# A three-layer hybrid (Mamba, MoE, Griffin, MoE): the Mamba prologue reordered, one gather for each MoE tile, Griffin's transposes moved

**Profile.** The page is one execution under the profiler, slowest core; times in us unless marked ns, Lnnn a source line. Parts: engine busy times, 40 slices in busy tenths (PEclk is TensorE's granted clock), DMA queues, the critical chain, the costliest instruction groups (busy, mean ns, idle before and its releaser), DMA issues. The chain is left out here.

```text
span 833.1 us, 12647 instructions
## 1 busy us (share of the span) xinstructions
PE 727.1 (87%) x3204; PEld 535.8 (64%) x3205; DVE 456.8 (55%) x1259; ACT 363.5 (44%) x764; POOL 366.7 (44%) x538
## 2 busy tenths in 40 slices
PE   3679888898988899799947889999999999999993
PEld 3567667676766565465625678878787776566662
DVE  4634767867786763343324565575666455543432
ACT  2384577778775331113105356446635542111110
POOL 2133456666766644345533321443342133545452
PEclk8777989999999999999989899999999999999998
DMA  7593266976211114622231000000000001222221
GB/s 220 185 280 117 99 200 174 256 197 181 81 45 62 40 65 150 147 71 57 73 98 46 0 1 1 14 13 13 1 14 13 8 27 38 71 64 70 64 71 43
DMA packets 51647, 70.14 MB, mean 84 GB/s; under 512 B 11208, under 2 KB 39504, under 8 KB 51600
## 3 DMA queue, kind: packets, MB, share of 16 engines
q1 hardware_dynamic: 43296, 47.58, 19.5%
q0 software_dynamic: 7776, 21.49, 8.8%
q10 hardware_dynamic: 528, 0.52, 0.2%
HBM read 42.71 MB, written 26.87 MB: 84 GB/s over the span
## 5 line engine op out<-in xcount | busy, mean ns | idle before, releaser
L1927 PE MATMUL b<-arena 128*128 128x256 f32 x384 | 86.7, 381 | 6.0 <-ACT arena L2055 6.0
L1621 PE MATMUL b<-down,shared 128*128 x336 | 82.4, 389 | 6.0 <-issue 3.1
L1632 ACT ACTIVATE shared<-b 128x512 f32<-128x512 f32 x42 | 25.1, 596 | 137.2 <-PE b L1594 137.2
L1927 PEld LDWEIGHTS b<-arena 128*128 128x128 f32 x384 | 71.5, 189 | 17.5 <-ACT arena L2055 5.7
L1594 PE MATMUL b<-gate,shared 128*128 x168 | 80.1, 599 | 2.8 <-ACT shared L1627 1.2
L1681 POOL DMA_INDIRECT shared<-slots_in,row_now_again x42 | 40.6, 966 | 90.2 <-DVE shared L1669 88.4
L1594 PE MATMUL b<-up,shared 128*128 x168 | 79.0, 593 | 0.0
L1621 PEld LDWEIGHTS b<-down,shared 128*128 128x128 f32 x336 | 61.8, 193 | 17.1 <-issue 10.2
L1088 DVE SCALAR_TENSOR_TENSOR b<-arena,b 128x256 f32<-128x256 f32 x144 | 59.8, 481 | 8.9 <-ACT b L885 8.7
L1675 POOL DMA_INDIRECT shared<-slots_in,row_now x46 | 45.6, 992 | 38.1 <-DVE row_now L1641 17.1
L1654 DVE TENSOR_TENSOR shared<-shared,b 128x512 f32<-128x512 f32 x42 | 28.8, 686 | 53.7 <-PE b L1594 47.2
(11 more groups left out here) (305 smaller groups left out, 1577.8 us busy)
## 6 DMA issues: line engine op xcount, KB each, us to landing
slots_in<-zeros SPq DMA_DIRECT2D x16, 1040.0 KB, 9.9
down<-csd SPq DMA_DIRECT2D x16, 512.0 KB, 4.6
gate<-in_L_ffn_gate_w_dram SPq DMA_DIRECT2D x1, 4096.0 KB, 14.4
up<-in_L_ffn_up_w_dram SPq DMA_DIRECT2D x1, 4096.0 KB, 16.5
down<-in_L_ffn_down_w_dram SPq DMA_DIRECT2D x1, 3072.0 KB, 15.3
x<-x SPq DMA_DIRECT2D x8, 256.0 KB, 4.6
x<-in_L_attn_a_u_dram SPq DMA_DIRECT2D x3, 512.0 KB, 4.8
arena<-in_L_attn_b_up_W_dram SPq DMA_DIRECT2D x2, 768.0 KB, 9.2
```

Of the source, the lines that this page charges most:

```text
L1621: last = pe.matmul(b_y[:, 0:D], hT[:, k, :], w["down"][:, bass.ds(ex, 1), k, :].rearrange("p a f -> p (a f)"), start=(k == 0), stop=(k == ...
L1632: act.activation(sg[:, :], b_gate[:, :], ACT.Silu).then_inc(sg_done, 1)
L1927: last = pe.matmul(up_banks[f % 3][:, half * ST:(half + 1) * ST], w[name][:, k, f * P:(f + 1) * P], x1nT[:, k, :], start=(k == 0), stop=(k ...
```

**Starting point.**

| what | value |
|---|---|
| median of three runs | 840.41 us |
| profiled execution, its own time | 835.01 us |
| its span | 833.1 us |
| PE busy | 727.1 us (87%) |
| DVE, ACT, POOL busy | 456.8, 363.5, 366.7 us |
| PE busy and granted clock, 20 to 40 us | 14.05 of 20 us, 0.75 |
| the same, 40 to 60 us | 14.44 of 20 us, 0.77 |
| the same, 60 to 80 us | 17.93 of 20 us, 0.72 |
| the same, 540 to 600 us (Griffin) | 56.93 of 60 us, 1.00 |
| the same, 720 to 780 us (second MoE) | 59.34 of 60 us, 1.00 |

**Computes.**

```python
x = x + mamba(layernorm(x))     # 8 heads of 64, state 128
x = x + moe(layernorm(x))       # 8 experts, 256 -> 512 -> 256
x = x + griffin(layernorm(x))   # RG-LRU, then a gated MLP 256 -> 768 -> 256
x = x + moe(layernorm(x))

# mamba
zxbcdt = u @ W_in.T
z, xBC, dt = split(zxbcdt)
xBC = silu(causal_conv4(xBC) + conv_b)          # x, B, C
dt = softplus(dt + dt_bias); A = -exp(A_log)
dA_cs = cumsum(dt * A)
L = exp(tril(dA_cs_i - dA_cs_j))
y = ((C @ B.T) * L * dt) @ x + (C @ state) * exp(dA_cs) + Dp * x
yg = y * silu(z)
out = (yg * rsqrt(mean(yg*yg) + eps) * norm_w) @ W_out.T

# griffin, the part around the moved transposes
x1 = left * right @ out_W + out_b + x
x1n = rmsnorm(x1, norm2_w)
out = gelu(x1n @ up1_W + up1_b) * (x1n @ up2_W + up2_b) @ down_W + down_b + x1

# moe
e = argmax(x @ router_w); p = max(sigmoid(x @ router_w))
out = p * ((silu(x @ gate_w[e]) * (x @ up_w[e])) @ down_w[e])
```

**Patch.**

1. Mamba's prologue. `pe_setup` no longer waits for the copies of W_out; ScalarE makes them in `act_wout`, behind the first two copies of transposed x, and `a_bank` uses two other PSUM banks. The last group of W_in is copied by ScalarE instead of VectorE. `pe_dt` now makes the dt products of one step (two tiles) and is called between other pieces; the last one is in the first slot. The sums and their transpose come ahead of the transposes of step 2 and of the third xbc group. VectorE computes the statistics of tiles 12 to 15 ahead of dt. The loads of x come earlier among the small ones.
2. MoE. The second gather is gone. ScalarE copies each fetched tile through three buffers (`row_a`, `row_b`, `row_c`), one copy for each stage, and the tile's end reads the last. `pool_load` waits for the first of these copies.
3. Griffin. The transposes of x1n stand ahead of `pe_left` where there is both an earlier and a later step, and the wait for their copy stands behind it. ScalarE's copy of the first MoE tile stands in the last step's body.

```diff
@@ -624,10 +624,9 @@
                                      wout_raw[:, r, ib * P:(ib + 1) * P], ident[:, :])
             t.then_inc(wout_ps, 1)
         pe.wait_ge(win_done, 6)
-        pe.wait_ge(wout_done, 4)
 
     def a_bank(s):
-        return b[7] if s == 1 else b[0]
+        return b[5] if s == 1 else b[6]
 
     def pe_A(pe, s):
         pe.wait_ge(xn_done, at(s, 2))
@@ -654,14 +653,19 @@
     def xbc_bank(s, g):
         return b[4] if (s, g) == (0, 2) else b[1 + g % 2]
 
-    def pe_dt(pe, k):
+    def pe_dt(pe, s):
+
+        k = batch_of(2 * s)
         t0, t1 = BATCH[k]
-        pe.wait_ge(xnT_done, after(t1 // 2))
-        for t in range(t0, t1):
+        if k and 2 * s == t0:
+            pe.wait_ge(wout_done, 4)
+        pe.wait_ge(xnT_done, after(s + 1))
+        for t in (2 * s, 2 * s + 1):
             for kd in range(KD):
                 last = pe.matmul(chain_bank[k][:, (t - t0) * NH:(t - t0 + 1) * NH], xnT[:, kd, t * P:(t + 1) * P],
                                  winT[:, kd, DT0:DPROJ], start=(kd == 0), stop=(kd == KD - 1))
-        last.then_inc(dt_ps, 1)
+        if 2 * s + 2 == t1:
+            last.then_inc(dt_ps, 1)
 
     def pe_cums(pe, k):
@@ -754,23 +758,28 @@
         pe_A(pe, 0)
         pe_A(pe, 1)
         pe_dt(pe, 0)
+        pe_dt(pe, 1)
         pe_xbc(pe, 0, 0)
         pe_xbc(pe, 0, 1)
+        pe_cums(pe, 0)
+        pe_csT(pe, 0)
         pe_A(pe, 2)
         pe_xbc(pe, 0, 2)
-        pe_cums(pe, 0)
-        pe_csT(pe, 0)
         pe_A(pe, 3)
+        pe_dt(pe, 2)
         pe_A(pe, 4)
+        pe_dt(pe, 3)
         pe_A(pe, 5)
+        pe_dt(pe, 4)
         pe_xt(pe, 0, 0)
         pe_cb(pe, 0, 0)
         pe_A(pe, 6)
+        pe_dt(pe, 5)
         pe_z(pe, 0, 0)
         pe_xbc(pe, 1, 0)
         pe_A(pe, 7)
+        pe_dt(pe, 6)
         pe_xbc(pe, 1, 1)
-        pe_dt(pe, 1)
 
     def pe_slot(pe, s, t):
         n, more = s + 1, 2 * s + t + 1 < NT
@@ -778,6 +787,8 @@
         following = (s, 1) if t == 0 else (n, 0)
         pe_yd(pe, s, t)
         pe_yoff(pe, s, t)
+        if t == 0 and s == 0:
+            pe_dt(pe, NS - 1)
         if more:
             pe_xt(pe, *following)
             pe_cb(pe, *following)
@@ -849,9 +860,11 @@
 
 
     def act_setup(act):
-        for i in (0, 2, 4):
+        for i in (0, 2, 4, 5):
             act.wait_ge(win_ps, i + 1)
             act_copy_win(act, i)
+
+    def act_wout(act):
         act.wait_ge(par_loaded, 16 * 6)
         act.activation(neg_a[:, :], neg_a[:, :], ACT.Exp).then_inc(par_done, 1)
         for g in range(2):
@@ -957,13 +970,14 @@
     def act_before(act):
         act_A(act, 0)
         act_A(act, 1)
+        act_wout(act)
         act_dt(act, 0)
         act_xbc(act, 0, 0)
         act_xbc(act, 0, 1)
-        act_A(act, 2)
         act_sums(act, 0)
         act_csT(act, 0)
         act_grow(act, 0)
+        act_A(act, 2)
         act_xbc(act, 0, 2)
         act_A(act, 3)
         act_A(act, 4)
@@ -1022,6 +1036,7 @@
         if s == 0:
             act_sums(act, 1)
         if n == NS:
+            M["act_keep"](act, 0)
             M["act_x"](act, 0)
         act_sq(act, s, 1)
         if s == 0:
@@ -1032,15 +1047,20 @@
             act_silu(act, n + 1, 0)
 
     def act_end(act):
-        x, silu = M["act_x"], M["act_silu"]
+        x, silu, keep, pass_on = (M["act_" + n] for n in "x silu keep pass_on".split())
         silu(act, 0)
+        M["act_second_row"](act)
         x(act, 1)
         R["act_rows"](act, NS - 1)
         silu(act, 1)
         for piece in R["act"]:
             piece(act, NS - 1)
+        keep(act, 2)
         for n in range(2, EARLY):
             x(act, n)
+            pass_on(act, n - 1)
+            if n + 1 < EARLY:
+                keep(act, n + 1)
             silu(act, n)
@@ -1050,7 +1070,7 @@
         v.wait_ge(part_done, 1)
         v.tensor_scalar(r["x"][:, :, ID], c["thresh"][:, :], c["part"][:, :], None, ALU.add).then_inc(part_done, 1)
         v.memset(xpre[:, :, 0:TAPS - 1], 0.0).then_inc(halo_done, 1)
-        for i in (1, 3, 5):
+        for i in (1, 3):
             v.wait_ge(win_ps, i + 1)
             v.tensor_copy(*win_group(i)).then_inc(win_done, 1)
@@ -1178,12 +1198,12 @@
         dve_xn(v, 1)
         dve_stats(v, 4, 8)
         dve_stats(v, 8, 12)
+        dve_stats(v, 12, 16)
         dve_par(v)
         dve_dt_head(v, 0)
         dve_dt(v, 0)
-        dve_stats(v, 12, 16)
+        dve_xn(v, 2)
         dve_conv(v, 0, 0)
-        dve_xn(v, 2)
         dve_conv(v, 0, 1)
         dve_xn(v, 3)
         dve_xn(v, 4)
...
@@ -1461,14 +1476,14 @@
 
     def later_loads(sp):
         load_x(sp, 1)
+        load_x(sp, 2)
         for dst, src in ((dt_bias, "dt_bias"), (neg_a, "A_log")):
             sp.dma_start(dst[:, :], a[src].partition_broadcast(P)).then_inc(par_loaded, 16)
         sp.dma_start(conv_w[:, :, :], a["conv_w"].rearrange("(r p) w -> p r w", p=P)).then_inc(par_loaded, 16)
+        load_x(sp, 3)
         for dst, src in ((conv_b, "conv_b"), (norm_w, "norm_w")):
             sp.dma_start(dst[:, :], a[src].rearrange("(r p) -> p r", p=P), allow_slow_non_contiguous=True).then_inc(par_loaded, 16)
-        load_x(sp, 2)
         sp.dma_start(d_skip[:, :], a["Dp"].partition_broadcast(P)).then_inc(par_loaded, 16)
-        load_x(sp, 3)
         load_router(sp)
         sp.dma_start(r["a_param"][:, :], a["a_param"].rearrange("(k p) -> p k", p=P), allow_slow_non_contiguous=True).then_inc(
             soft_loaded, 16)
...
@@ -1626,6 +1641,34 @@
         act.wait_ge(xT_ps, after(s + 1))
         act.activation(xT[:, :, :].rearrange("p k t -> p (k t)"), b_x[:, 0:D], ACT.Copy).then_inc(xT_done, 1)
 
+    def act_keep(act, s):
+
+        act.wait_ge(xin_loaded, s * 16 + 16)
+        act.wait_ge(kept_b, after(s))
+        act.activation(row_a[:, :], xin[:, :], ACT.Copy).then_inc(kept_a, 1)
+
+    def act_keep_b(act, s):
+        act.wait_ge(kept_a, after(s + 1))
+        act.wait_ge(kept_c, after(s))
+        act.activation(row_b[:, :], row_a[:, :], ACT.Copy).then_inc(kept_b, 1)
+
+    def act_keep_c(act, s):
+        act.wait_ge(kept_b, after(s + 1))
+        act.wait_ge(y_done, after(s * 2))
+        act.activation(row_c[:, :], row_b[:, :], ACT.Copy).then_inc(kept_c, 1)
+
+    def act_second_row(act):
+
+        act_keep_b(act, 0)
+        act_keep_c(act, 0)
+        act_keep(act, 1)
+        act_keep_b(act, 1)
+
+    def act_pass_on(act, s):
+
+        act_keep_c(act, s)
+        act_keep_b(act, s + 1)
+
     def act_silu(act, s):
         act.wait_ge(gu_ps, after(s * 2 + 1))
         act.wait_ge(h_done, after(s))
@@ -1644,9 +1687,6 @@
         dve_norm(v, s)
         dve_pick(v, s + 1)
 
-    def dve_pick_again(v, s):
-        v.tensor_copy(row_now_again[:, :], rows[:, bass.ds(s, 1)]).then_inc(picked_again, 1)
-
     def dve_h(v, s):
         v.wait_ge(sg_done, after(s + 1))
         v.wait_ge(gu_ps, after(s * 2 + 2))
@@ -1661,40 +1701,34 @@
     def dve_y(v, s):
 
         v.wait_ge(y_ps, after(s + 1))
-        v.wait_ge(xres_loaded, s * 16 + 16)
+        v.wait_ge(kept_c, after(s + 1))
         if not isinstance(s, int) or s:
             v.wait_ge(y_stored, s * 16)
-        v.tensor_copy(token[:, :], xres[:, ID:ID + 1]).then_inc(y_done, 1)
-        dve_pick_again(v, s + 1)
-        v.scalar_tensor_tensor(out=yout[:, :], in0=b_y[:, 0:D], scalar=xres[:, PROB:PROB + 1], in1=xres[:, 0:D],
+        v.tensor_copy(token[:, :], row_c[:, ID:ID + 1]).then_inc(y_done, 1)
+        v.scalar_tensor_tensor(out=yout[:, :], in0=b_y[:, 0:D], scalar=row_c[:, PROB:PROB + 1], in1=row_c[:, 0:D],
                                op0=ALU.mult, op1=ALU.add).then_inc(y_done, 1)
 
     def pool_load(g, s):
         g.wait_ge(xs_done, after(s))
+        wait_apart(g, waits_passed_g, kept_a, after(s))
         wait_apart(g, waits_passed_g, picked, after(s + 1))
         g.indirect_dma_start(xin[:, :], None, slots_in[:, :], bass.IndirectOffsetOnAxis(row_now[:, 0:1], 0)).then_inc(
             xin_loaded, 16)
 
-    def pool_load_again(g, s):
-        g.wait_ge(y_done, after(s * 2))
-        wait_apart(g, waits_passed_g, picked_again, after(s + 1))
-        g.indirect_dma_start(xres[:, :], None, slots_in[:, :], bass.IndirectOffsetOnAxis(row_now_again[:, 0:1], 0)).then_inc(
-            xres_loaded, 16)
-
     def pool_store(g, s):
         wait_apart(g, waits_passed_g, y_done, after(s * 2 + 2))
         g.indirect_dma_start(dst, bass.IndirectOffsetOnAxis(token[:, 0:1], 0), yout[:, :], None).then_inc(y_stored, 16)
 
     return {"pe_x": pe_x, "pe_gate": pe_gate, "pe_gate_up": pe_gate_up, "pe_up": pe_up, "pe_hT": pe_hT, "pe_down": pe_down,
             "act_x": act_x, "act_silu": act_silu, "dve_norm": dve_norm, "dve_pick": dve_pick, "dve_x": dve_x,
-            "dve_pick_again": dve_pick_again, "dve_h": dve_h, "dve_hT": dve_hT, "dve_y": dve_y, "pool_load": pool_load,
-            "pool_load_again": pool_load_again, "pool_store": pool_store, "sems": sems}
```

(56 more changed lines are left out.)

**Effect.** The kernel takes 807.57 us (median of four runs, 804.45 to 813.48) against 839.49 us before (four runs, 837.14 to 840.58).

A forecast was written before the change was run, and what follows sets the result against it. TensorE was taken to bound the kernel nearly everywhere (87% busy). From 840.4 us, 9 for Mamba's prologue and 4 for Griffin were taken off, with 0 for MoE, giving 827 us, 8 times in 10 between 820 and 835.

The forecast's parts named there:

- the three places: Mamba's prologue, counted as 9 us less; Griffin, 4 us less; MoE, 0.
- The start of the prologue: Mamba's prologue: first transposes of x wait 5.66 us for copies of W_out; could start at about 12 instead of 17.53.
- The sum for the prologue: Mamba's prologue: start at 12, some 37 us TensorE work, few us idle; slot at 53 to 56, not 65; 9 us counted.
- The burst of 48 narrow dt products: Before Mamba's first slot: 9.15 us in one burst; afterwards fills gaps, with two tiles, 1.5 us, going into slot 0.
- The sums: Mamba's prologue: made at about 23, not 35.78; DRAM copy queues behind gate weights until near 32; masks near 39, not 44.6.
- Griffin: Griffin's steps: transposes go first, so the 0.60 us copy and about 0.1 us passing on hide; six steps, 4 us.
- MoE: MoE: 40.6 us of gathers leave GpSimd, worth nothing in the loop with TensorE 99% busy; counted 0.
- The forecast's strongest way to a slower kernel: MoE: waits from ScalarE's row copies stretch 42 tiles by 0.4 us, 17 us; prologue returns 9: 844 us; slower overall 0.06.
- the turn from Griffin: Two turns into MoE: shorter GpSimd list gives back about 1 us each; ScalarE's extra copies take about as much.

**Why the prediction was wrong.**

The forecast was 827 us, 8 times in 10 between 820 and 835; the kernel took 807.57 us. The direction and the three places were right, the sizes of all three were too small, most of all that of the prologue. The main cause of the outcome is Mamba's reordered prologue: that part alone, on the kernel before, took 817.17 us, ratio 0.9745, which is 21.4 of the 30 us. Griffin's moved transposes alone took 835.19 us (ratio 0.9936, 5.4 us), the single gather alone 836.67 us (ratio 0.9962, 3.2 us). The three add up to 30.0 us; the whole change gave a ratio of 0.9641, which is 30.1 us. Each figure is sure to 2 or 3 us only, but no large part hides another.

- **The start of the prologue: right.** The forecast let the first transposes of x start at about 12 us once the copies of W_out were out of the way; they start at 11.69 instead of 17.53. With the copies and their wait put back in front, the kernel took 816.77 us, 7.7 us more than the kernel after, and the first slot started 4.9 us later.
- **The sum for the prologue: the step that failed.** The forecast added a start at 12, some 37 us of TensorE work and a few us of idle time to a first slot at 53 to 56 us instead of 65, which is 9 to 12 us, and of these it counted the lowest, 9. The slot starts at 47.55 us, 17.5 us earlier than before. The idle time was rated rightly: 5.2 us are left of 17.7. The work was not: it took 30.6 us. Of the 6.4 us between, 2.9 were never in the trace of before: TensorE was busy there for 35.65 us ahead of the slot, 34.1 without the 1.5 us of dt products that were to move into it. (Added row by row the durations give 36.5, but neighbouring rows overlap.) The other 3.5 us lie in the clock at which the same pieces ran. The first transposes of x, the first 16 dt products and the first 16 xbc products took 1.94, 3.58 and 5.25 us before, at a granted clock of 0.50 that rose to 0.69 over the last of them, and take 1.04, 1.95 and 3.70 us at 1.00; the z product went the other way, from 1.98 to 3.76 us. Over the whole prologue the clock is hardly higher (0.76 against 0.74).
- **No term for what the burst did behind itself.** The burst of 48 narrow dt products, each 8 columns wide, was counted as its own 9.15 us. With the burst put back alone the kernel took 820.34 us, 10.3 us more than the kernel after. Its trace shows the first slot starting only 2.1 us late and then taking 17.8 us instead of 13.3, at a granted clock of 0.50 for the first 7.4 us. In the kernel before, the first slot had a clock of 0.80 and took 15.4 us; in the kernel after 1.00 and 13.3 us. So within Mamba the spread pays more by where the slow clock falls than by the earlier start, and the forecast had the slot's length unchanged. By the last slot the lead is 20.7 us, 3.2 more than at the first.
- **The sums: right that they would not hold the slot, but they gave nothing at its start.** The forecast had the copy of the running sums through DRAM queue behind the 4 MB load of the gate weights, with the masks at 39 us. The traces bear the queueing out: the small store went out at 22.6 us, and its reload was issued at 32.0, 0.2 us after the gate weights had landed; with the sums put back 5.0 us later, the store went out at 27.5 us, and the reload again 0.2 us after the gate weights, at 31.0. The masks were made at 36.9 and 36.7 us, and the kernel with the late sums took 810.39 us, not clearly more than the kernel after.
- **Griffin: the mechanism was right, the term too small.** The forecast hid a copy of 0.6 us with 0.1 us of passing on in each of six steps, 4 us. What went was the whole stretch from the transposes to the up product beyond the next issue: 1.46 us became 0.44 us. Each step is 1.0 us shorter (28.98 to 27.93), and six steps make 6 us, of which 5.4 us were measured alone.
- **MoE: the term was zero and should have been 3.** In a loop with TensorE 99% busy the forecast saw nothing to gain. But with the second gather gone TensorE's waits for the normalised tile fell from 4.6 to 2.5 us in the middle of the first MoE. The second gather had stood ahead of the next tile's gather on GpSimd; that this is how it held the tile is argued from the order of the list, not tried by itself. The forecast's strongest way to a slower kernel had ScalarE's copies stretch every tile by 0.4 us, 17 us in all (its 844 us comes out only with Griffin's 4 us taken off as well); in the loop no such cost is seen. They cost at the turn from Griffin, where the forecast had about nothing: the way from the last x1n transposes to the first gate product went from 20.6 to 24.9 us, because a gather on GpSimd waited for the first copy, and the router's count waited behind that gather. GpSimd in the kernel after:

```profile
655.17 1.01 POOL L1715 DMA_INDIRECT shared<-slots_in,row_now  x1 [11.10 <-ACT shared L1648]
656.21 0.22 POOL L347 TENSOR_TENSOR cum<-cum,arena 128x8 f32<-128x8 f32 x1
```

The Trainium skill, "Perfetto Trace Analysis", section "Tensor Engine Instruction (MATMUL, LD_WEIGHTS)", says that ScalarE, VectorE and GpSimd take their instructions strictly first in, first out. The trace agrees: a count of 0.22 us stood behind a gather that itself waited 11.1 us.

What remains open is the larger part of the prologue's head start. Of the 17.5 us at the first slot, the copies of W_out put back take away 4.9 and the burst put back 2.1. Even with the copies of W_out back in front, TensorE stood idle for only 3.4 us between the first transposes and the first slot (34.26 - 30.89), where it had been 12.0 us before. Something else in the reordering took those waits away: VectorE's normalisation of step 2, say, starts at 20.66 us instead of 31.67. The order of the statistics, of the loads, the other banks and the last group of W_in were not tried one by one.

**What to carry to other kernels.**

Take the work of a stretch from its busy time, not from durations of overlapping rows, price a piece at the clock it will have, and read the granted clock in the stage behind a moved piece as well as in its own; here a burst of narrow products cost more in the slot behind it than by holding that slot up. Where an engine's instruction newly waits for another engine, look at what stands behind it in its list: the copy that came late cost the most at a turn between phases, not in the loop. A saving inside a step that repeats is best read from the start of one piece to the start of the next, idle time and fill together, not from the duration of the instruction that is hidden.

**What the runs showed of the hardware that was not expected.**

TensorE without a gap is not TensorE at full clock. Windows of the kernel after:

```profile
11.70:26.80 15.10, 9.85 (x62) 8.19 (x60) 14.19 (x56) 8.89 (x22) 2.48 (x2) 1.00 0.89 263
26.80:36.00 9.20, 9.20 (x45) 9.20 (x46) 5.12 (x15) 5.19 (x9) 0.00 (x0) 0.50 0.56 169
36.00:42.00 6.00, 6.00 (x17) 3.93 (x16) 0.75 (x1) 5.39 (x15) 4.44 (x6) 0.50 1.07 326
42.00:47.55 5.55, 5.55 (x29) 4.77 (x29) 1.68 (x5) 4.31 (x11) 0.95 (x1) 0.83 1.08 273
47.55:57.00 9.45, 9.32 (x52) 6.67 (x50) 7.96 (x17) 6.22 (x13) 6.67 (x6) 1.00 1.04 374
```

From 11.7 to 26.8 us it worked 9.85 of 15.10 us at 1.00, the level of 2.4 GHz. It was then busy for all of 26.8 to 42 us, with transposes, 8-column dt products and the first z products among its work, at 0.50, the 1.2 GHz level, and came back to 1.00 some 3.6 us before the first slot. With the dt products in one burst, the clock fell within a stretch in which TensorE never stopped (0.87, then 0.66, then 0.50). The Trainium skill, "TensorE: Matmul & The Clock Gate", Part 1, says: "the default state is throttled, and activity releases the throttle". If the busy time of the profile is taken as that activity, these rows don't agree with it, and they decide; no run here shows what does release the clock.

A small store can take as long as the large load in front of it. The 16 KB of sums, issued 6.3 us and 10.9 us behind the 4 MB load on the same queue, had landed when the load had, some 9 and 3.5 us later; issued after the load had landed, they took 1.4 us.
